# A gather-bound graph layer: the setup ahead of the edge pipeline reordered, its first loads and casts moved

**Profile.** One profiled execution on the slowest core, in us unless ns is written; L12 is line 12 of the kernel. 1 busy time (PEld: TensorE's weight loads), 2 busy tenths in 40 slices (PEclk: granted clock), 3 DMA queues, 4 the chain that ended last, 5 costly groups with the idle time before them and its releaser, 6 DMA issues.

```text
span 961.0 us, 22248 instructions
## 1 busy us (share of the span) xinstructions
PE 909.1 (95%) x4808; PEld 705.3 (73%) x4808; DVE 842.2 (88%) x2707; ACT 767.4 (80%) x1570; POOL 545.8 (57%) x507
## 2 busy tenths in 40 slices
PE   0799999999999999999999999999999999999996
PEld 0688877877887778777777677777777777777774
DVE  6599999999898999999998788888888888888885
ACT  0478877777687787777777689999999999999997
POOL 7677777777777777777774333333333333333331
PEclk9999999999999999999999999999999999999998
DMA  7677878877777777778878467767777777777772
GB/s 201 176 206 222 224 227 226 227 220 224 206 222 215 219 223 229 227 225 214 231 220 224 146 171 208 207 199 210 203 202 206 204 206 203 209 203 201 209 204 95
DMA packets 216761, 199.28 MB, mean 207 GB/s; under 512 B 19233, under 2 KB 172000, under 8 KB 216730
## 3 DMA queue, kind: packets, MB, share of 16 engines
q1 hardware_dynamic: 187990, 145.23, 53.5%
q0 software_dynamic: 12624, 25.92, 11.5%
q10 hardware_dynamic: 16116, 27.81, 7.7%
HBM read 145.21 MB, written 53.67 MB: 207 GB/s over the span
## 4 chain that ended last, share of the span: by engine, by line
PE 45%; POOL 37%; issue 12%; DMA 2%; DVE 2%; ACT 1%; ACTq 1%; SPq 0%; DVEq 0%
POOL src_rows L301 37%; PE src_ps L925 9%; PE hid_ps L917 9%; PE lo_ps L909 7%; PE hi_ps L909 6%; PE hid_ps L865 3%; PE hid_ps L867 3%; PE hid_ps L866 3%; PE spare_ps L936 1%; PE small_ps L936 1%; PE msg_ps L936 1%; PE row_ps L936 1%; DMA src_rows<-in_x_dram,src_idx 1%; DMA grid_i<-in_dst_grid_dram 0%; DMA w1c<-bias_part 0%
## 5 line engine op out<-in xcount | busy, mean ns | idle before, releaser
L301 POOL DMA_INDIRECT src_rows<-in_x_dram,src_idx x392 | 387.3, 988 | 124.4 <-issue 118.2
L327 POOL TENSOR_TENSOR window_lo<-ewindow,window_hi 128x640 fp32r<-128x640 f32 x98 | 153.0, 1561 | 271.5 <-DVE pick L735 265.6
L686 DVE TENSOR_SCALAR pick<-place,win_row 128x284 fp32r<-128x284 f16 (+4 forms) x490 | 149.8, 370 | 4.8 <-issue 4.8
L735 DVE TENSOR_SCALAR pick<-count,ewin_node 128x264 fp32r<-128x264 f16 (+4 forms) x490 | 139.2, 352 | 1.6 <-PE lo_ps L909 1.2
L514 ACT ACTIVATE hid_hi<-hid_ps 128x512 fp32r<-128x512 f32 x98 | 58.8, 600 | 99.5 <-PE hid_ps L867 99.5
L701 DVE TENSOR_TENSOR_SCAN max_T<-restart,max_T,spare_ps 128x512 f32<-128x512 bf16 x97 | 123.5, 1273 | 11.3 <-ACT spare_ps L520 10.2
L859 PE MATMUL hi_ps<-pick,window_hi 128*128 128x284 f32 (+4 forms) x490 | 131.2, 286 | 0.4 <-DVE window_lo L690 0.4
L909 PE MATMUL hi_ps<-pick,window_hi 128*128 128x264 f32 (+4 forms) x490 | 128.6, 284 | 1.6 <-issue 1.6
L859 PE MATMUL lo_ps<-pick,window_lo 128*128 128x284 f32 (+4 forms) x490 | 128.9, 299 | 0.0
L909 PE MATMUL lo_ps<-pick,window_lo 128*128 128x264 f32 (+4 forms) x490 | 128.0, 294 | 0.0
L925 PE MATMUL src_ps<-hid_T,u 128*128 128x512 f32 x196 | 106.0, 623 | 1.7 <-DVE max_T L742 1.0
(11 more groups left out here) (139 smaller groups left out, 2150.4 us busy)
## 6 DMA issues: line engine op xcount, KB each, us to landing
ewindow<-msg_rows SPq DMA_DIRECT2D x98, 330.0 KB, 3.7
window<-in_x_dram SPq DMA_DIRECT2D x98, 320.0 KB
msg_rows<-max_rows ACTq DMA_DIRECT2D x98, 264.0 KB
x_T<-in_x_cols_dram SPq DMA_DIRECT2D x98, 256.0 KB, 3.0
out_dram<-out_rows SPq DMA_DIRECT2D x97, 256.0 KB, 3.0
place<-place_rows SPq DMA_DIRECT2D x98, 128.0 KB
restart<-restart_rows SPq DMA_DIRECT2D x98, 128.0 KB, 3.4
src_rows<-in_x_dram,src_idx POOLq DMA_INDIRECT x392
```

What stands on the lines that cost most here:

```text
L301: pool.indirect_dma_start(out=src_rows[:, slot, q, :], out_offset=None, in_=x[:, :], in_offset=bass.IndirectOffsetOnAxis(ap=src_idx[:, c, ...
L327: pool.tensor_tensor(window_lo[:, slot % 2, :, :], ewindow[:, slot, :, 0:D], window_hi[:, slot, :, :].bitcast(F32), ALU.subtract).then_inc ...
L686: last = dve.tensor_scalar(pick[:, two, at], place[:, slot, first:end], win_row[:, tile:tile + 1], None, ALU.is_equal)
L735: last = dve.tensor_scalar(pick[:, two, at], count[:, first:end], ewin_node[:, two, tile:tile + 1], None, ALU.is_equal)
```

**Old kernel.**

| what | before |
|---|---|
| time, median of 3 runs | 965.12 us (963.18 to 966.15) |
| the profiled execution: time, its span | 963.2 us, 961.0 us |
| busy: TensorE, VectorE, ScalarE, GpSimd | 909.1 (95%), 842.2 (88%), 767.4 (80%), 545.8 us (57%) |
| busy in 0 to 30 us: TensorE, VectorE, ScalarE, GpSimd | 1.23, 17.97, 2.02, 20.43 us |
| busy in 100 to 200 us: TensorE, VectorE, ScalarE, GpSimd | 98.22, 94.59, 78.84, 76.22 us |
| granted clock of TensorE, mean of the run | 0.993 |
| chain that ended last, share of the span | TensorE 45%, GpSimd 37%, issue 12% |
| `src_idx` (196 KB), from issue at 0.74 us to landing | 2.2 us |

**Task.**

```python
# x 50000 x 128 f32; src, dst, edge_weight 50000 each, dst sorted; D = 128
def reference(x, src, dst, edge_weight, W1, b1, W2, b2, U1, c1, U2, c2):
    msg_in = concatenate([x[src], x[dst], edge_weight[:, None]], axis=1)
    msg = relu(msg_in @ W1 + b1) @ W2 + b2
    agg = segment_max(msg, dst, num_segments=n)
    agg = where((deg > 0)[:, None], agg, 0)        # deg: edges of each node
    upd = relu(concatenate([x, agg], axis=1) @ U1 + c1) @ U2 + c2
    return layernorm(x + upd)                      # no scale or shift, eps 1e-5
```

**Modification.** GpSimd's program ahead of the first gather loses the memsets of `ones_b` (dropped), of `w12` and of `max_rows` (both to VectorE, first thing). The load of the edge weights goes from the SyncE queue to the head of ScalarE's. VectorE splits the edge weights first, then does `dst_f`, `place_h` and, right behind them, `bases`. SyncE stores `place_rows` as soon as `place_h` is there, and loads the first four slabs (`window`) and places ahead of the branch. The casts of `count`, `node_base`, `win_row` and the high parts of four weights go from VectorE to ScalarE. The splits of the `W1` row and of `b1` become one over a tile of 3 x 256, `c2` is no longer split or moved (`general()` loads it itself), so six small moves remain of nine. TensorE waits for these moves, the low parts and `w12` only at the first `layer_1`, not ahead of the branch.

```diff
@@ gpsimd
             pool.memset(ident[:, :], 0.0)
             pool.memset(ones[:, :], 1.0)
-            pool.memset(ones_b[:, :], 1.0)
             pool.memset(eps[:, :], EPS)
-            pool.memset(w12[:, :, :], 1.0)
-            pool.iota(count_i[:, :], pattern=[[1, CH]], base=0, channel_multiplier=0)
+            pool.iota(win_row_i[:, :], pattern=[[P, 5]], base=0, channel_multiplier=1)
             pool.iota(bound_i[:, :], pattern=[[0, 1]], base=0, channel_multiplier=CH)
             pool.iota(node_base_i[:, :], pattern=[[CH, NC]], base=0, channel_multiplier=0)
-            pool.memset(max_rows[:, :, :, 0:D], 0.0)
-            pool.memset(max_rows[:, :, :, D:DE], NONE)
-            pool.iota(win_row_i[:, :], pattern=[[P, 5]], base=0, channel_multiplier=1).then_inc(s_fill, 1)
+            pool.iota(count_i[:, :], pattern=[[1, CH]], base=0, channel_multiplier=0).then_inc(s_fill, 1)
@@ sync
-            sp.dma_start(w_f[:, 0, :], w_rows_in).then_inc(s_lists, 16)
             sp.dma_start(dst_c[:, :, :], dst_cols).then_inc(s_end_lists, 16)
             sp.dma_start(next_c[:, :, :], next_cols).then_inc(s_end_lists, 16)
-            sp.wait_ge(s_lists_f, 1)
-            sp.dma_start(dst_rows, dst_f[:, :]).then_inc(s_dst_rows, 16)
-            sp.wait_ge(s_restart, 1)
-            sp.dma_start(place_rows, place_h[:, :]).then_inc(s_place_stored, 16)
-            sp.dma_start(restart_rows, restart_b[:, :]).then_inc(s_place_stored, 16)
-            sp.wait_ge(s_fill, 1)
+            sp.wait_ge(s_rows_set, 1)
             sp.dma_start(msg_rows[EP:ROWS, :]...).then_inc(s_beyond, 16)
-            sp.wait_ge(s_place_stored, 16 * 2)
+            sp.wait_ge(s_place, 1)
+            sp.dma_start(place_rows, place_h[:, :]).then_inc(s_place_stored, 16)
+            sp.dma_start(dst_rows, dst_f[:, :]).then_inc(s_dst_rows, 16)
+            def load_window(c, slot):
+                first = sp.value_load(bases[0:1, bass.ds(c, 1)], min_val=0, max_val=N)
+                sp.dma_start(window[:, slot, :, :], x[bass.ds(first, WIN), :]...).then_inc(s_window_in[slot], 16)
+            def load_place(c, slot):
+                sp.dma_start(place[:, slot, :], place_rows[bass.ds(c, 1), :].to_broadcast([P, CH])).then_inc(s_place_in[slot], 16)
             sp.wait_ge(s_base, 1)
+            load_window(0, 0)
+            sp.wait_ge(s_place_stored, 16)
+            load_place(0, 0)
+            for c in range(1, SLOTS):
+                load_window(c, c)
+                load_place(c, c)
+            sp.wait_ge(s_restart, 1)
+            sp.dma_start(restart_rows, restart_b[:, :]).then_inc(s_restart_stored, 16)
@@ scalar
-            act.dma_start(bias_f[:, 0, 0:D], c2...).then_inc(s_small, 16)
-            act.dma_start(bias_f[:, 0, D:2 * D], b1...).then_inc(s_small, 16)
-            act.dma_start(w1c_f[:, 0, :], W1[2 * D:2 * D + 1, :].to_broadcast([3, D])).then_inc(s_small, 16)
+            act.dma_start(w_f[:, 0, :], w_rows_in).then_inc(s_lists, 16)
+            act.dma_start(row_f2[:, 0, 0:D], W1[2 * D:2 * D + 1, :].to_broadcast([3, D])).then_inc(s_small, 16)
+            act.dma_start(row_f2[:, 0, D:2 * D], b1...).then_inc(s_small, 16)
...
                 act.dma_start(w_rows[:, 3 * k:3 * k + 3, :], w_part[:, :, :]).then_inc(s_w_stored, 16)
+            act.wait_ge(s_fill, 1)
+            act.activation(count[:, :], count_i[:, :], ACT.Copy)
+            act.activation(node_base[:, :], node_base_i[:, :], ACT.Copy)
+            act.activation(win_row[:, :], win_row_i[:, :], ACT.Copy).then_inc(s_counts, 1)
+            act.wait_ge(s_weights, 16 * 10)
+            for whole, hi in ((w1a, w1a_hi), (w1b, w1b_hi), (w2, w2_hi), (u1b, u1b_hi)):
+                act.activation(hi[:, :], whole[:, :], ACT.Copy).then_inc(s_whole, 1)
             act.wait_ge(s_split, 2)
             for k in range(3):
-                act.dma_start(w1c12[3 * k:3 * k + 3, :], w1c_part[:, k, :]).then_inc(s_moved, 16)
-                act.dma_start(c2_3[k:k + 1, :], bias_part[0:1, k, 0:D]).then_inc(s_moved, 16)
-                act.dma_start(w1c12[9 + k:10 + k, :], bias_part[0:1, k, D:2 * D]).then_inc(s_moved, 16)
-            act.wait_ge(s_weights, 16 * 10)
+                act.dma_start(w1c12[3 * k:3 * k + 3, :], row_part[:, k, 0:D]).then_inc(s_moved, 16)
+                act.dma_start(w1c12[9 + k:10 + k, :], row_part[0:1, k, D:2 * D]).then_inc(s_moved, 16)
@@ vector
+            dve.memset(w12[:, :, :], 1.0).then_inc(s_w_ones, 1)
+            dve.memset(max_rows[:, :, :, 0:D], 0.0)
+            dve.memset(max_rows[:, :, :, D:DE], NONE).then_inc(s_rows_set, 1)
+            dve.wait_ge(s_lists, 16)
+            split(lambda k: w_part[:, k, :], w_f[:, 0, :], w_f[:, 1, :]).then_inc(s_split, 1)
             dve.wait_ge(s_dst_lists, 16 * 2)
             dve.tensor_copy(dst_f[:, :], dst_i[:, :]).then_inc(s_lists_f, 1)
             dve.wait_ge(s_lists_f, 1)
-            dve.tensor_scalar(place_h[:, :], dst_f[:, :], dst_f[:, 0:1], None, ALU.subtract)
+            dve.tensor_scalar(place_h[:, :], dst_f[:, :], dst_f[:, 0:1], None, ALU.subtract).then_inc(s_place, 1)
+            dve.wait_ge(s_base_T, 1)
+            dve.tensor_copy(bases[:, 0:NC], row_ps[0:1, 0:NC]).then_inc(s_base, 1)
...
+            dve.wait_ge(s_misfit_sum, 1)
+            dve.tensor_scalar(any_misfit[:, :], msg_ps[0:1, 0:1], 0.5, None, ALU.is_gt).then_inc(s_misfit, 1)
             dve.wait_ge(s_const, 1)
             dve.tensor_copy(bound[:, :], bound_i[:, :])
             dve.tensor_scalar(last_sq[:, :], ones[0:NC, 0:NC], dst_f[:, CH - 1:CH], None, ALU.mult).then_inc(s_last, 1)
-            dve.wait_ge(s_misfit_sum, 1)
-            dve.tensor_scalar(any_misfit[:, :], msg_ps[0:1, 0:1], 0.5, None, ALU.is_gt).then_inc(s_misfit, 1)
-            dve.wait_ge(s_base_T, 1)
-            dve.tensor_copy(bases[:, 0:NC], row_ps[0:1, 0:NC]).then_inc(s_base, 1)
-            dve.wait_ge(s_lists, 16)
-            split(lambda k: w_part[:, k, :], w_f[:, 0, :], w_f[:, 1, :]).then_inc(s_split, 1)
-            dve.wait_ge(s_small, 16 * 3)
-            split(lambda k: bias_part[:, k, :], bias_f[:, 0, :], bias_f[:, 1, :])
-            split(lambda k: w1c_part[:, k, :], w1c_f[:, 0, :], w1c_f[:, 1, :]).then_inc(s_split, 1)
+            dve.wait_ge(s_small, 16 * 2)
+            split(lambda k: row_part[:, k, :], row_f2[:, 0, :], row_f2[:, 1, :]).then_inc(s_split, 1)
...
-            for whole, hi, lo in ((w1a, w1a_hi, w1a_lo), ...):
-                own(dve.tensor_copy(hi[:, :], whole[:, :]))
+            for n, (whole, hi, lo) in enumerate(((w1a, w1a_hi, w1a_lo), ...)):
+                dve.wait_ge(s_whole, n + 1)
                 dve.tensor_tensor(lo[:, :], whole[:, :], hi[:, :].bitcast(F32), ALU.subtract).then_inc(s_parts, 1)
-            dve.tensor_copy(count[:, :], count_i[:, :])
-            dve.tensor_copy(node_base[:, :], node_base_i[:, :])
-            own(dve.tensor_copy(win_row[:, :], win_row_i[:, :]))
+            dve.wait_ge(s_counts, 1)
@@ tensor
             pe.wait_ge(s_const, 1)
+            pe.wait_ge(s_lists_f, 1)
+            pe.transpose(row_ps[0:1, 0:NC], dst_f[:, 0:1], ident[0:NC, 0:NC]).then_inc(s_base_T, 1)
             pe.wait_ge(s_misfits, 1)
             pe.matmul(msg_ps[0:1, 0:1], ones[0:NC, 0:1], misfits[:, :], start=True, stop=True).then_inc(s_misfit_sum, 1)
-            pe.transpose(row_ps[0:1, 0:NC], dst_f[:, 0:1], ident[0:NC, 0:NC]).then_inc(s_base_T, 1)
...
             pe.wait_ge(s_weights, 16 * 10)
-            pe.wait_ge(s_moved, 16 * 9)
-            pe.wait_ge(s_fill, 1)
-            pe.wait_ge(s_parts, 4)
@@ layer_1
                     if later(c, 1):
                         pe.wait_ge(s_hid, c)
+                    else:
+                        pe.wait_ge(s_moved, 16 * 6)
+                        pe.wait_ge(s_w_ones, 1)
+                        pe.wait_ge(s_parts, 4)
```

More of the change, by code:

```diff
@@ L81, in gnn_layer @@
         ones = sb("ones", [P, P], F32)
-        ones_b = sb("ones_b", [3, P], BF16)
         count_i = sb("count_i", [P, CH], I32)
@@ L95, in gnn_layer @@
         b1_col, b2_col, c1_col = sb("b1_col", [P, 1], F32), sb("b2_col", [P, 1], F32), sb("c1_col", [P, 1], F32)
-        w1c_f = sb("w1c_f", [3, 2, D], F32)
-        w1c_part = sb("w1c_part", [3, 3, D], BF16)
+        row_f2 = sb("row_f2", [3, 2, 2 * D], F32)
+        row_part = sb("row_part", [3, 3, 2 * D], BF16)
         w1c12 = sb("w1c12", [12, D], BF16)
-        bias_f = sb("bias_f", [3, 2, 2 * D], F32)
-        bias_part = sb("bias_part", [3, 3, 2 * D], BF16)
         c2_col = sb("c2_col", [P, 1], F32)
-        c2_3 = sb("c2_3", [3, D], BF16)
         near_i = sb("near_i", [NC, CH + 1], I32)
@@ L146, in gnn_layer @@
         tile_dst_row, tile_w = sb("tile_dst_row", [P, P], I32), sb("tile_w", [1, P], F32)
-        w1c_row = sb("w1c_row", [1, D], F32)
+        w1c_row, c2_row = sb("w1c_row", [1, D], F32), sb("c2_row", [1, D], F32)
         ewindow = sb("ewindow", [P, SLOTS, 5, DE], F32)
@@ L191, in gnn_layer @@
```

(58 more changed lines are left out.)

**Effect.** Run time went down by 0.78%.

| what | changed kernel |
|---|---|
| time, median of 8 runs | 957.46 us (955.86 to 962.15), beside 965.26 us for the kernel before |
| ratio to the kernel before | 0.9922, 95% interval 0.9901 to 0.9943 |
| second comparison (10 runs, beside 19 of the kernel before) | 957.99 us beside 965.05 us, ratio 0.9925, interval 0.9899 to 0.9951 |
| the profiled execution: time, its span | 956.42 us, 954.5 us |
| busy: TensorE, VectorE, ScalarE, GpSimd | 907.3, 842.7, 769.5, 542.9 us |

A forecast was written before the change was run, and what follows sets the result against it. The prediction took GpSimd's gathers to bound the edge stage, with a TensorE-bound node stage of unchanged length behind. An earlier start (2.1 us) plus the closed hole (4.9 us) made 7.0 us: 958.1 us, range 954.8 to 961.8.

The forecast's parts named there:

- The bound: Edge stage: GpSimd's 392 gathers of 988 ns, about 0.30 us issue between them, set the pace until 507 us.
- the hole: Ahead of the 17th gather: the 4.94 us wait for TensorE's first four transposes goes, worth 4.9 us.
- the first term of the sum, the start: GpSimd ahead of the gathers: memsets leave, first gather at about 3.8 us instead of 5.88, worth 2.1 us.
- strongest rival: First 16 gathers: VectorE's extra work and slab loads stretch each to 1.59 us, 10 us in all: 968 us; slower, chance 0.02.

**Why the prediction was right, and where its sum wasn't.**

**The bound agrees with the traces.** The prediction said that GpSimd's gathers set the pace until the last of them, so that the change is worth what it takes off GpSimd's time up to the 17th gather, the first that waits for TensorE. In three traces of each kernel the 17th gather starts at 32.40 us in the mean before and at 27.26 after, 5.1 us sooner; the stretch behind it takes 485.5 and 485.1 us, and the span ends 5.0 us sooner. In the means nothing gave it back. The direct test of this is weaker. With about 6 us of memsets put on GpSimd ahead of its first gather in the changed kernel, the 17th gather came 3.0 us later and the median rose by 2.5 to 3.1 us, to 960.53 us. But in the trace the stretch behind was 481.1 us and the last gather was no later than in the changed kernel, and the changed kernel with TensorE's waits put back ahead of its branch, whose 17th gather came only 0.2 us later, took 959.94 us. That a delay up to the 17th gather is always passed on whole isn't shown.

**The main cause of the gain is the hole that closed.** The kernel before stood still for 4.94, 6.43 and 6.23 us ahead of its 17th gather, waiting for TensorE's first transposes; the changed one for 0.30 us, the ordinary time between two gathers. That is 5.6 us in the mean, more than the whole 5.1 us. The prediction put this term at 4.9 us, from the one trace in which it was smallest.

**What closed it was named too narrowly.** The prediction gave two reasons: TensorE no longer waits for the small moves ahead of its branch, and the setup of ScalarE and VectorE ends sooner. To close the hole only the second is needed. With TensorE's waits put back ahead of the branch in the changed kernel, the first transposes slipped from 15.80 to 26.10 us, and the wait ahead of the 17th gather was 0.61 us. (The time was 959.94 us, 0.9968 of the kernel before, 0.9951 to 0.9985; whether the 2 to 2.5 us above the changed kernel are scatter or a cost of the waits that the trace doesn't show stays open.) With the waits released in the kernel before and nothing else changed, the 17th gather ran at 26.60 us, and a hole of 5.89 us opened ahead of the 21st instead; the time was 0.9983 of the kernel before (0.9961 to 1.0005). The 17th gather needs TensorE's first four transposes and the 21st the second four, and the second four stand behind the first pick (the 0/1 matrix that VectorE makes and TensorE multiplies by), which stands behind VectorE's setup. So both have to end sooner, the moves that ScalarE issues and the setup of VectorE. In the changed kernel the last move is issued at 19.86 us instead of 24.80, and VectorE's first pick begins at 23.73 us instead of 29.07:

```profile
29.07 1.41 DVE L686 TENSOR_SCALAR pick<-place,win_row 128x284 fp32r<-128x284 f16 x5 [4.77 <-issue]
```

The prediction put the second four transposes near 26 us and they came at 28.50, since VectorE stood still for 4.49 us ahead of its first pick. It cost nothing: the 21st gather, which waits for them, starts at 32.27 us behind 0.30 us of issue.

**The step that failed is the first term of the sum, the start.** The prediction put the first gather at 3.8 us, 2.1 us sooner, and added that to the hole. Measured, it started at 4.59 us in the mean, 1.3 us sooner, since the index list, estimated near 3.3 us, landed only 3.5 us after its issue at 0.73 us in the changed kernel's first trace (2.2 us in the kernel before). And the first sixteen gathers then took 22.4 us from the first start to the end of the 16th, against 20.65 before: the fourth alone took 2.93 us in each trace, where 0.94 is usual. So the start gave 1.3 and took 1.7, and was worth -0.4 us. The prediction had such a stretching only as its strongest rival, at 0.6 us for each gather; it was there at a sixth of that, 1.7 us instead of 10, and nearly all of it in one gather. The changed kernel's first trace shows work of VectorE beside that gather, as the rival had it, though no extra work (the kernel before does the same tests from 7.29 to 9.49 us):

```profile
8.48 2.93 POOL L295 DMA_INDIRECT src_rows<-in_x_dram,src_idx  x1 [0.30 <-issue]
8.51 0.67 DVE L647 TENSOR_TENSOR flags<-near_i 98x512 f32<-98x512 int32 x1
...
9.11 1.48 DVE L649 SCALAR_TENSOR_TENSOR flags<-grid_i 98x128 f32<-98x128 int32 x7
```

The gather ends at 11.41 us, 0.82 us after the last of VectorE's tests of the lists (10.59), and so it does in the changed kernel's other two traces.

**The terms don't add as long as there is a hole.** With the memsets taken off GpSimd alone in the kernel before, the first gather started at 3.51 us, 2.37 us sooner, the hole grew to 8.55 us, and the 17th gather started at 32.87 us, where the kernel before has it (31.24 to 33.06); the time was 0.998 of the kernel before (0.995 to 1.001). An earlier start ahead of a wait on another engine only lengthens the wait. In the changed kernel there is no hole, and only then does the start count.

**The forecast time was hit partly by luck.** 5.6 - 0.4 = 5.1 us (rounded) is what the traces show, against a forecast of 7.0, and the medians say 7.8 and 7.1 us. The intervals of the two comparisons reach from 5.5 to 9.6 and from 4.7 to 9.7 us, so the traced 5.0 us stands at their lower edge. The traced executions themselves were nearer to each other than the medians are: 963.2, 962.2 and 966.2 us before and 956.4, 958.9 and 960.3 after, 5.4 us apart in the mean. So the traces account for what they timed, and whether the remaining 2 to 3 us of the medians are scatter stays open. The forecast had the start too large by 2.5 us and the hole too small by 0.7 us; that the medians came out near its sum is not the merit of its terms.

What scatters is seen in the gathers. The stretch from the 17th to the last differs by up to 4.5 us between executions of the same kernel. In the first trace of the kernel before:

```profile
45.60 0.81 DVE L690 TENSOR_TENSOR window_lo<-window,window_hi 128x640 fp32r<-128x640 f32 x1
45.64 1.59 POOL L301 DMA_INDIRECT src_rows<-in_x_dram,src_idx  x1 [0.30 <-issue]
```

A gather that starts just inside VectorE's subtraction takes 1.59 us instead of 0.94. All 16 gathers of that length in this trace start 0.04 or 0.05 us into it, and the 12 of about 1.2 us start 0.40 to 0.47 us into it: each ends about 0.82 us after the subtraction does. The changed kernel's first trace has 13 and 14 of them. In the six traces of the two kernels all 186 gathers from the 17th on that took over 1.12 us end 0.81 to 0.87 us after such a subtraction. The Trainium skill, "SBUF — State Buffer", section "Summary: rules for kernel authors", has it that where a VectorE instruction has two inputs in SBUF and the GpSimd instruction reads SBUF, the second one to issue blocks fully until the first is done; these rows agree with that. How many gathers meet a subtraction differs from execution to execution. It isn't the whole of the scatter: the longest stretch, 487.53 us, has only ten gathers of 1.59 us, but two of 2.78 and 2.94 us near its end, which start 1.1 and 1.3 us ahead of a subtraction and end 0.83 us after it. What held them before it began isn't shown.

**What to carry to other kernels.**

Where one engine is the bound behind a setup, follow it to its first wait for another engine: work taken off ahead of that wait is worth nothing until the other side is faster, and relaxing one wait only helps if the next slot's wait isn't set by the same thing, so look two or three slots ahead. Count the slots on the timeline itself; an off-by-one in which gather is "the 17th" put the room ahead of the 21st at 1.2 us instead of 2.7 and helped here to expect a hole that never opened. Of a change worth less than 1%, take two or three traces of each kernel before giving a part of the difference to a stretch: a single pair showed 2.2 us in the steady stretch, and the means of three 0.4 us. And run the kernel of comparison beside every variant: here three variants of the changed kernel took 959.75 to 960.53 us with their 17th gathers at 27.49, 29.47 and 30.29 us, and without the changed kernel beside them it can't be told what the rise of each is due to.

**What the runs showed of the hardware.**

- An engine stood still between its last setup instruction and its first one behind the branch, with nothing that the profile shows as a cause: VectorE for 4.49 us in the changed kernel, 4.77 us in the kernel before and 5.42 us in the latter with TensorE's waits released, ScalarE for 1.6 us after its last move. It isn't a fixed time: with GpSimd's memsets moved to VectorE in the kernel before it was 1.57 us on VectorE. In the changed kernel 5.78 us of memsets queued on VectorE ahead of the branch delayed the first instruction behind it by only 2.49 us. The Trainium skill, "Runtime: NRT & Kernel Launch", section "Instruction fetch mechanics", says that a taken branch whose target isn't in the present window makes the sequencer fetch it first; an idle time that queued work hides agrees with that, but no run here took the branch away, so it isn't shown to be the cause.
- A gather can be held through a whole chain of VectorE's two-input instructions. The fourth gather of the changed kernel took 2.93 us in all three traces. It starts 0.03 us ahead of VectorE's tests of the lists (one instruction of 0.67 us and seven of 0.27 us each, 8.51 to 10.59 us in the first trace) and ends 0.82 us after them, the same 0.82 us as behind the subtractions of the edge stage. With the gathers started late in the changed kernel, the third one began 0.45 us into the seven and took 1.86 us, again until 0.82 us after their end. By the start times the fourth gather was first and VectorE second, and the gather was held all the same, so these times alone don't say which of the two holds the other. Nor is a gather held each time: in the first trace of the kernel before, gathers started 0.02 us into the same tests (at 7.31 us) and in the midst of them (at 8.56 us) and took 0.95 us each. Other things lie near the fourth gather and fit less well: it ends 1.03 to 1.48 us after ScalarE's table load, which differs from trace to trace where the 0.82 us doesn't; the slow issue of `dst_rows` on the SyncE queue (1.25 us) took only 0.44 us in the kernel with VectorE's setup made longer, and the gather 2.94 us all the same; and beside the stores of `w_rows` in the kernel before (from 16.27 us) gathers took 1.01 and 1.08 us. No run moved the tests alone.
